# A selective-scan layer on eight cores: b moves from the scan's input into the stationary matrix of the state sums

## What was changed

GpSimd no longer forms dt·u·b. It makes diag(b), a 128x128 matrix in bf16, from the identity, one for each scan (16 places); the scan runs on dt·u as it lies in `s_uT` (bf16), and TensorE's sum takes diag(b) in place of the identity. The recurrence is linear, so b can be applied after it. The exponentials go to three places in SBUF (`s_ab`) instead of two PSUM banks, and the sums to three PSUM places instead of one. The scratch that software DMA descriptors use is set to 8192 bytes.

```diff
--- before.py
+++ after.py
@@ -121,16 +121,11 @@
 
 
 
-def place(k):
-    q, i = k // 128, k % 128
-    if LEN[q] > 256:
-        return k % 3, 0, k - 2
-    i += 128 * (q - min(j for j in range(NQ) if LEN[j] <= 256))
-    return k % 3, 256 * (i // 3 % 2), (k - i - 2 + i % 3 if i < 6 else k - 5)
+NDG = 16
 
 
 def build_nc():
-    nc = bass.Bass("TRN2", target_bir_lowering=False)
+    nc = bass.Bass("TRN2", target_bir_lowering=False, dynamic_dma_scratch_size=8192)
 
     def ext(n, sh, dt=F32):
         return nc.dram_tensor(n, sh, dt, kind="ExternalInput").ap()
@@ -179,7 +174,8 @@
         s_t0 = SB("s_t0", [128, 2, D], F32)
         s_t2 = SB("s_t2", [128, D], BF16)
         s_q1 = SB("s_q1", [128, D], BF16)
-        s_dun = SB("s_dun", [128, 3, 512], F32)
+        s_ab = SB("s_ab", [128, 3, 512], F32)
+        s_dg = SB("s_dg", [128, NDG, 128], BF16)
         s_bo = SB("s_bo", [128, D], BF16)
         s_bd = SB("s_bd", [128, KC], F32)
         s_nega = SB("s_nega", [128, KC * NST], F32)
@@ -207,8 +203,7 @@
             def PS(n, sh, dt):
                 return st.enter_context(nc.psum_tensor(n, sh, dt))
 
-            p_ab = PS("p_ab", [128, 2, 512], F32)
-            p_y = PS("p_y", [128, 512], F32)
+            p_y = PS("p_y", [128, 3, 512], F32)
             p_r = [PS(f"p_gu{i}", [128, 512], F32) for i in range(3)]
             p_r34 = PS("p_gu34", [128, 2, 512], F32)
         with ExitStack() as st:
@@ -247,7 +242,7 @@
         g_st = [SEM(f"g_st{i}") for i in range(4)]
         t_lnT, a_lnT, t_q1T, a_q1T = SEM("t_lnT"), SEM("a_lnT"), SEM("t_q1T"), SEM("a_q1T")
         t_b, a_pr, a_sp, g_dl, g_du = SEM("t_b"), SEM("a_pr"), SEM("a_sp"), SEM("g_dl"), SEM("g_du")
-        a_exp, g_dun, v_scan, g_sv, t_sum, a_y = (SEM("a_exp"), SEM("g_dun"), SEM("v_scan"), SEM("g_sv"),
+        a_exp, g_dg, v_scan, g_sv, t_sum, a_y = (SEM("a_exp"), SEM("g_dg"), SEM("v_scan"), SEM("g_sv"),
                                                   SEM("t_sum"), SEM("a_y"))
         t_wo, a_wo, g_x1, v_q1 = SEM("t_wo"), SEM("a_wo"), SEM("g_x1"), SEM("v_q1")
         a_p1, v_p1, v_as, t_m, v_m = SEM("a_p1"), SEM("v_p1"), SEM("v_as"), SEM("t_m"), SEM("v_m")
@@ -375,12 +370,13 @@
 
             def sums():
                 for u in range(NSCAN // 4):
+                    h.wait_ge(g_dg, 4 * u + 4)
                     h.wait_ge(v_scan, 4 * u + 4)
-                    if u % 4 == 0 and u > 0:
-                        h.wait_ge(a_y, u // 4)
+                    if u % 4 == 0 and u >= 12:
+                        h.wait_ge(a_y, u // 4 - 2)
                     ln = LEN[u // 32]
                     for n in range(4):
-                        i = h.matmul(p_y[:, 0:ln], s_ident[:], s_s[:, (4 * u + n) % 12, 0:ln],
+                        i = h.matmul(p_y[:, u // 4 % 3, 0:ln], s_dg[:, (4 * u + n) % NDG, :], s_s[:, (4 * u + n) % 12, 0:ln],
                                      start=(u % 4 == 0 and n == 0), stop=(u % 4 == 3 and n == 3))
                     i.then_inc(t_sum, 1)
                     yield
@@ -516,7 +512,7 @@
                     c = tc - FIRST[q]
                     h.wait_ge(t_lnT, tc + 1)
                     if q >= 2:
-                        h.wait_ge(g_dun, 128 * (q - 1))
+                        h.wait_ge(v_scan, 128 * (q - 1))
                         h.wait_ge(t_b, 8 * (q - 1))
                     h.activation(out=s_uT[:, q % 2, :, c * 128:(c + 1) * 128],
                                  in_=p_lnT[:].rearrange("p (k q) -> p k q", q=128), func=AF.Copy).then_inc(a_lnT, 1)
@@ -549,9 +545,9 @@
                         h.wait_ge(g_dl, 8 * q + dc + 1)
                     if k == 0:
                         h.wait_ge(v_ap, 2)
-                    if k >= 2:
-                        h.wait_ge(v_scan, k - 1)
-                    h.activation(out=p_ab[:, k % 2, 0:LEN[q]], in_=s_dl[:, q % 2, dc, 0:LEN[q]], func=AF.Exp,
+                    if k >= 3:
+                        h.wait_ge(v_scan, k - 2)
+                    h.activation(out=s_ab[:, k % 3, 0:LEN[q]], in_=s_dl[:, q % 2, dc, 0:LEN[q]], func=AF.Exp,
                                  scale=s_nega[:, k % 128:k % 128 + 1]).then_inc(a_exp, 1)
                     yield
 
@@ -560,7 +556,7 @@
                     q = qd // KC
                     h.wait_ge(t_sum, 4 * qd + 4)
                     h.wait_ge(a_exp, 16 * qd + 16)
-                    h.activation(out=s_dl[:, q % 2, qd % 8, 0:LEN[q]], in_=p_y[:, 0:LEN[q]],
+                    h.activation(out=s_dl[:, q % 2, qd % 8, 0:LEN[q]], in_=p_y[:, qd % 3, 0:LEN[q]],
                                  func=AF.Copy).then_inc(a_y, 1)
                     yield
 
@@ -688,11 +684,11 @@
                         h.wait_ge(g_sv, min(u - 2, 32 * (NQ - 1)))
                     if q > 0 and k % 128 == 0:
                         h.wait_ge(g_sv, 32 * q)
+                    if k % 16 == 0:
+                        h.wait_ge(g_du, 8 * q + k % 128 // 16 + 1)
                     h.wait_ge(a_exp, k + 1)
-                    h.wait_ge(g_dun, k + 1)
-                    b, at, over = place(k)
-                    h.tensor_tensor_scan(s_s[:, k % 12, 0:LEN[q]], p_ab[:, k % 2, 0:LEN[q]],
-                                         s_dun[:, b, at:at + LEN[q]],
+                    h.tensor_tensor_scan(s_s[:, k % 12, 0:LEN[q]], s_ab[:, k % 3, 0:LEN[q]],
+                                         s_uT[:, q % 2, k % 128 // 16, 0:LEN[q]],
                                          s_state[:, k % 128:k % 128 + 1] if q > 0 else 0.0,
                                          ALU.mult, ALU.add).then_inc(v_scan, 1)
                     yield
@@ -851,14 +847,10 @@
 
             def scans():
                 for k in range(NSCAN):
-                    q, dc, n = k // 128, k % 128 // 16, k % 16
-                    if n == 0:
-                        h.wait_ge(g_du, 8 * q + dc + 1)
-                    b, at, over = place(k)
-                    if over > 0:
-                        h.wait_ge(v_scan, over)
-                    h.tensor_scalar(s_dun[:, b, at:at + LEN[q]], s_uT[:, q % 2, dc, 0:LEN[q]],
-                                    s_bprm[:, k % 128:k % 128 + 1], 1.0, ALU.mult, ALU.mult).then_inc(g_dun, 1)
+                    if k >= NDG:
+                        h.wait_ge(t_sum, (k - NDG) // 4 + 1)
+                    h.tensor_scalar(s_dg[:, k % NDG, :], s_ident[:], s_bprm[:, k % 128:k % 128 + 1], 1.0,
+                                    ALU.mult, ALU.mult).then_inc(g_dg, 1)
                     yield
 
             def states():
```

## The computation

```python
# x: (8, 2048, 1024); 16 states for each of 1024 channels
u = layernorm(x)
delta = softplus(u @ Wd.T + bd)
a_pos = softplus(a_log) + 1e-4
def step(state, inp):                      # over the 2048 tokens
    u_t, dt = inp
    state = exp(-dt * a_pos) * state + dt * b_param * u_t
    return state, state.sum(-1)            # sum over the 16 states
x = x + layernorm(y @ Wo.T + bo)           # y: the sums
# then a gated feed-forward layer: ternary weights, int8 activations
gate = silu(bitlinear(v, w_gate))          # v = layernorm(x)
x = x + layernorm(bitlinear(gate * bitlinear(v, w_up), w_down))
```

## The kernel as it stood

| | before |
|---|---|
| time, median of 3 (lowest to highest) | 1413.92 us (1413.3 to 1415.32) |
| span of the profiled execution | 1416.7 us, cores 1403.5 to 1416.7 |
| VectorE busy | 1042.7 us (74%) |
| TensorE busy | 1025.1 us (72%) |
| ScalarE busy | 898.1 us (63%) |
| GpSimd busy | 771.1 us (54%) |
| chain of waits, by engine | DVE 27%, PE 26%, issue 16%, POOL 11%, ACT 10%, DMA 8% |
| chain of waits, by line | scan 19%, gate and up matmuls 15%, product `s_dun` 8% |
| first and last scan start | 85.0 and 1246.8 us |
| busy from 85 to 1247 us | TensorE 851.57, VectorE 958.59, ScalarE 815.23, GpSimd 721.77 us |

### One profiled run, no edit

One profiled execution on the slowest core, in us unless ns is written; L12 is line 12 of the kernel. 1 busy time (PEld: TensorE's weight loads), 2 busy tenths in 40 slices (PEclk: granted clock), 3 DMA queues, 4 the chain that ended last, 5 costly groups with the idle time before them and its releaser, 6 DMA issues.

```text
span 1416.7 us, 21053 instructions; the slowest of 8 cores (1403.5 to 1416.7 us)
## 1 busy us (share of the span) xinstructions
PE 1025.1 (72%) x5094; PEld 473.7 (33%) x5094; DVE 1042.7 (74%) x1390; ACT 898.1 (63%) x1348; POOL 771.1 (54%) x1116
## 2 busy tenths in 40 slices
PE   0445333231766588989899879899899989989994
PEld 0211000010322144444444434444444444444442
DVE  2468999555768898789999898888677887854221
ACT  0788777787869758855567864656775576533121
POOL 1476654899878765666445566464465643430000
PEclk9967555556878699999999999999999999999997
DMA  8996988799797683525624162474137341422442
GB/s 178 281 279 209 248 269 266 246 281 266 229 276 216 210 187 102 108 50 176 152 87 135 30 157 52 125 174 135 30 120 153 101 131 27 127 93 74 132 134 75
DMA packets 69387, 223.94 MB, mean 158 GB/s; under 512 B 7441, under 2 KB 11921, under 8 KB 69266
## 3 DMA queue, kind: packets, MB, share of 16 engines
q1 hardware_dynamic: 58642, 197.43, 44.8%
q0 software_dynamic: 10624, 25.17, 11.7%
HBM read 218.38 MB, written 20.97 MB: 169 GB/s over the span
## 4 chain that ended last, share of the span: by engine, by line
DVE 27%; PE 26%; issue 16%; POOL 11%; ACT 10%; DMA 8%; DVEq 1%; SPq 1%; POOLq 0%; ACTq 0%
DVE s_s L694 19%; PE p_gu L437 15%; POOL s_dun L860 8%; PE p_dn L472 5%; DMA stg<-wus 3%; ACT p_ab L554 2%; POOL stg L899 2%; DVE s_qs L772 2%; DMA stg<-wgs 1%; DMA s_onesf<-onesf 1%; PE p_y L383 1%; DMA s_td<-tdq 1%; PE p_wo L402 1%; ACT s_sg L615 1%; DVE s_h L768 1%
## 5 line engine op out<-in xcount | busy, mean ns | idle before, releaser
L554 ACT ACTIVATE p_ab<-s_dl,s_nega 128x512 f32<-128x512 bf16 (+1 forms) x640 | 380.2, 601 | 266.2 <-DVE s_s L694 264.3
L694 DVE TENSOR_TENSOR_SCAN s_s<-p_ab,s_state,s_dun 128x512 bf16<-128x512 f32 (+1 forms) x512 | 489.8, 1002 | 73.5 <-POOL s_dun L860 33.7
L860 POOL TENSOR_SCALAR s_dun<-s_uT,s_bprm 128x512 f32<-128x512 bf16 (+1 forms) x640 | 386.1, 608 | 257.1 <-DVE s_s L694 255.2
L383 PE MATMUL p_y<-s_s,s_ident 128*128 128x512 bf16 (+1 forms) x640 | 169.3, 395 | 215.5 <-DVE s_s L694 212.9
L437 PE MATMUL p_gu<-s_tu,s_q1T 128*128 128x512 fp8e4 x1024 | 240.1, 387 | 29.9 <-ACT s_sg L615 19.6
L472 PE MATMUL p_dn<-s_td,s_h 128*128 128x512 fp8e4 x1024 | 235.8, 382 | 6.1 <-ACT s_t L573 3.0
L437 PE MATMUL p_gu<-s_tg,s_q1T 128*128 128x512 fp8e4 x1024 | 231.2, 380 | 4.7 <-ACT s_tu L601 2.9
L694 DVE TENSOR_TENSOR_SCAN s_s<-p_ab,s_dun 128x512 bf16<-128x512 f32 x128 | 149.5, 1207 | 31.6 <-POOL s_dun L860 28.1
L383 PEld LDWEIGHTS p_y<-s_s,s_ident 128*128 128x128 bf16 x640 | 61.3, 105 | 318.8 <-issue 288.5
L768 DVE TENSOR_TENSOR s_h<-s_sg,p_gu 128x512 bf16<-128x512 bf16 x128 | 87.2, 683 | 98.2 <-PE p_gu L437 89.3
L437 PEld LDWEIGHTS p_gu<-s_tu,s_q1T 128*128 128x128 bf16 x1024 | 100.1, 99 | 155.4 <-issue 46.7
(11 more groups left out here) (76 smaller groups left out, 1040.9 us busy)
## 6 DMA issues: line engine op xcount, KB each, us to landing
s_td<-tdq SPq DMA_DIRECT2D x128, 512.0 KB, 4.6
stg<-wgs SPq DMA_DIRECT2D x64, 512.0 KB, 6.9
stg<-wus SPq DMA_DIRECT2D x64, 512.0 KB, 6.0
stg<-wdns SPq DMA_DIRECT2D x64, 512.0 KB, 5.7
s_x<-x SPq DMA_DIRECT2D x32, 512.0 KB, 4.7
s_w<-wdT POOLq DMA_DIRECT2D x4, 2048.0 KB, 20.3
s_w<-woT POOLq DMA_DIRECT2D x4, 2048.0 KB, 19.2
out<-s_x SPq DMA_DIRECT2D x16, 512.0 KB, 4.3
```

The costliest lines, as they stand in the source:

```text
L383: i = h.matmul(p_y[:, 0:ln], s_ident[:], s_s[:, (4 * u + n) % 12, 0:ln], start=(u % 4 == 0 and n == 0), stop=(u % 4 == 3 and n == 3))
L554: h.activation(out=p_ab[:, k % 2, 0:LEN[q]], in_=s_dl[:, q % 2, dc, 0:LEN[q]], func=AF.Exp, scale=s_nega[:, k % 128:k % 128 + 1]).then_inc ...
L694: h.tensor_tensor_scan(s_s[:, k % 12, 0:LEN[q]], p_ab[:, k % 2, 0:LEN[q]], s_dun[:, b, at:at + LEN[q]], s_state[:, k % 128:k % 128 + 1] if ...
L860: h.tensor_scalar(s_dun[:, b, at:at + LEN[q]], s_uT[:, q % 2, dc, 0:LEN[q]], s_bprm[:, k % 128:k % 128 + 1], 1.0, ALU.mult, ALU.mult).then ...
```

## Timing with the edit

Slower: a run takes 3.8% more time than it did.

The changed kernel takes 1470.46 us (1469.03 to 1471.61, 4 runs) against 1414.62 us (1413.3 to 1418.76, 4 runs) for the kernel before: a ratio of 1.0385, 95% interval 1.0367 to 1.0404, 56 us more. All traces and ratios here are of undisturbed runs; the median beside the experiments, 1416.93 us, holds one slower run of seven, and 1589.67 us one of five, which moves neither by more than 0.7 us.

A forecast was written before the change was run, and what follows sets the result against it. VectorE and GpSimd, holding each other up in the scan stage, were taken to bound the kernel. The 1414 us before plus 52 us of excess work plus 29 us of misfit gave 1495 us, range 1400 to 1590; slower 0.81.

The forecast's parts named there:

- The mechanism: Scan stage: a VectorE operation with two SBUF operands and a GpSimd operation exclude each other for their whole length; 1469 against 160 ns.
- The sum: Scan stage: scans 639, diagonals 239 and GpSimd's other work 336 add to 1214 us against 1162, so 52 us over.
- misfit: Scan stage: VectorE's other work, about 320 us, overlaps GpSimd's only in part; put at 29 us, a guess.
- The overlap: Scan stage: scans and GpSimd's work were taken to add up, 1214 us, with none running side by side.
- the price of the third places: Third places for exponentials and sums take slack out of short waits on ScalarE; no time was given.
- The diagonal's 373 ns: GpSimd: one 128-column diagonal matrix, from forms of 512 and 256 columns at 693 and 480 ns; 239 us in all.
- The other side: Scan stage: the scan doesn't contend and its 62 us of waits for GpSimd go, about 1352 us; faster 0.16.
- The rival: From the follow-up experiments: GpSimd reaches diagonals too late in its fixed order, so state sums hold TensorE up, 68.4 us; no chance given.

## Afterwards

### Why the prediction was right

**The main cause.** The change moved the scan's exponentials from PSUM to SBUF, so that the scan reads both of its operands in SBUF, and such a scan and a GpSimd instruction for the most part wait for each other. With two places for the exponentials and one for the sums, and the diagonals made in both, the kernel takes 1494.8 us with the exponentials in SBUF and 1401.2 with them in PSUM. In the kernel before, that move costs 173 us (1589.7 against 1416.9; the scratch for DMA descriptors moved with it, which it also did in the kernel of 1401.2 us). Of the 94 us between 1494.8 and 1401.2 the scans' own busy time makes 70 (708 against 639); a small part may be that ScalarE writes the exponentials more slowly to SBUF, for which scans wait 14 us longer, and this was not separated. The changed kernel's 56 us are, but for 2 us between the two series of runs, these steps, one after the other: the diagonals in place of the products, with exponentials in PSUM, 16 us saved (1401.2 against 1416.9); the exponentials moved to SBUF, 94 us lost; the third places, 24 us saved (1494.8 to 1470.5). Taken in another order the steps would have other sizes: the same move costs 173 us where GpSimd makes the products.

**The mechanism, right.** The prediction read it from one small operation of the trace before, a VectorE tensor_tensor of 128x1 elements with both operands in SBUF, which took 160 ns as a rule and 1.01 us when it started just after a GpSimd instruction, until that one's end. The trace bears it out beyond that one case: of the sixteen such operations, nine took 158 to 161 ns with no GpSimd instruction beside them, and each of the other seven, 263 to 1469 ns, ended within 0.02 us after a GpSimd instruction did. The scans behave the same: their minimum is unchanged (1190 ns for 512 tokens, 1193 before), their maximum went from 1225 to 2394 ns in the first chunk, and a GpSimd copy of four elements, 190 ns in the mean, took 614. Of the 218 scans over 1.3 us in the changed kernel, 217 began while a GpSimd instruction was under way. The Trainium skill, in "SBUF — State Buffer", section "SBUF: two separate sides", says that whichever of the two starts first gets the shared ports for the whole instruction and the other fully blocks. The trace agrees that the second one waits, but not for the whole of the recorded time: all 78 copies that were held up (over 0.3 us) ended about 0.02 us before the scan did, and the 71 scans of the first chunk that began during a GpSimd instruction and took over 1.3 us ended 1.07 to 1.09 us after it, where a scan by itself takes 1.19 us. So a part of each recorded time ran beside the other, and the prediction's "for their whole length" is a little too strong.

**The sum, 1495 us against 1470: near by luck in part.** The prediction set scans (639 us), diagonals (239) and the rest of GpSimd's work (336) one behind the other, 1214 us, 52 over the 1162 of before, and guessed 29 us of misfit, in which neither runs: about 1243 us from the first scan to the last. Measured, from the first scan's start to the last one's end, it is 1215 us, and its terms are others. By the durations with the exponentials in PSUM, scans are 639 and all of GpSimd's work 565 us; the trace has neither of them in 164 us; that gives 1367, so some 152 us ran side by side. The overlap, put at nothing, was 152 us and the misfit, guessed at 29, was 164: two mis-sized terms that nearly cancel. A third, the price of the third places, was named and given no time; they are worth 24 us, and the kernel without them took 1494.8 us, what was predicted for the kernel with them. So the sum of work is no rule for the time. With all but 16 of the diagonals left out it is 975 us, well under 1162, and the kernel was still 15 us slower than the kernel before (1431.8 against 1416.9). With GpSimd's products kept it is 1361 us, and the work passed in 1332. The diagonal's 373 ns, by a line through two shapes, was near: 388 where nothing blocks it.

**The other side, too fast.** The prediction put the kernel without contention at 1352 us, taking all 62 us that scans had waited for GpSimd as gained. With the exponentials in PSUM the diagonals gave 16 us, since the scans' waits for ScalarE rose from 30.8 to 76.2 us. That kernel has two places for the exponentials and one for the sums; exponentials in PSUM together with third places were not run. A wait that ends last by a little hides the next one; its whole length is not a gain.

**The rival.** That TensorE waits for diagonals made too late, 68.4 us in the changed kernel, is true and mostly a consequence: with two places for the exponentials and one for the sums these waits are 66.1 us with the exponentials in SBUF and 27.1 with them in PSUM, in the same order of work, and the latter kernel is faster than before.

### What to carry to other kernels

Before an operand of a two-operand VectorE instruction goes from PSUM to SBUF, add up that instruction's time and GpSimd's in each stage: where they exceeded the stage (1214 and 1361 us of 1162), it grew, though in the first case GpSimd's own task had become lighter. A sum below the stage doesn't clear the change: with 975 us of 1162 the kernel was still 15 us slower than before. Look in the trace before the change for one VectorE operation with two SBUF operands beside GpSimd, and compare its longest with its median; here one of 128x1 elements told the sign of a change of 640 scans. When one wait for an operand is removed, credit it only as far as the next operand's wait allows.

### What the runs showed of the hardware that was not expected

- Very small GpSimd instructions pay most for their size. The copy of four states is released by the end of a scan, when the next is about to start, and took 614 ns in the mean for 190. With nearly all diagonals gone it was still 629 ns: an idle GpSimd doesn't avoid the collision.
- Where nothing collides, the scan is not faster with both operands in SBUF, nor with a bf16 addend: 1190 ns at the least for 512 tokens, against 1193 with the factor in PSUM and a float32 addend, and 1265 ns in the mean with a state to carry on for either addend as long as the factor was in PSUM.
- ScalarE writes the exponentials a little slower to SBUF: 717 ns for 512 columns in the mean against 685 to PSUM, in the pair of kernels that differ in the place alone:

```profile
L550 ACT ACTIVATE s_ab<-s_dl,s_nega 128x512 f32<-128x512 bf16 x384 | 271.6, 717 | 176.1 <-DVE s_s L690 175.0
L550 ACT ACTIVATE p_ab<-s_dl,s_nega 128x512 f32<-128x512 bf16 x384 | 260.5, 685 | 147.9 <-DVE s_s L690 146.6
```
